# Second expert matrix of two sorted phases: VectorE copy to a slot, or read in place through a TensorE register

## The diff under test

TensorE loads the tile's column into a register of its own and reads the second matrix where it lies, in `region_a` or `region_b`; VectorE's load, copy and the semaphore `w2_ready` go. TensorE waits once per phase until the columns are written. The gated phase (m = 1) computes as before.

```diff
         def sorted_pe(pe, m):
+            W2 = SORTED[m]["widths"][-1]
+            w2 = col(M["region"], M["plan"], "w2" if m != 1 else "w12")
...
             def down(j, s):
                 pe.wait_ge(tile_h, first + j + 2)
-                pe.wait_ge(w2_ready, tile_no(m, 0) - (sorted_tiles(1) if m == 2 else 0) + j + 1)
                 earlier(pe, tile_y, m, j)
+                at = pe.value_load(tile_col[0:1, 1, bass.ds(j, 1)], min_val=0, max_val=(M["n"] - 1) * W2)
                 for fc in range(f):
                     ins = nc.tensor.matmul(ring[:, 2 + s, 0:P], sorted_h[:, s, fc * P:(fc + 1) * P],
-                                           w2t[:, s, fc * P:(fc + 1) * P], start=(fc == 0), stop=(fc == f - 1))
+                                           w2[:, bass.ds(at + fc * P, P)], start=(fc == 0), stop=(fc == f - 1))
...
             T(0, 0, 0)
+            pe.wait_ge(tiles_ready, m + 1)
...
         def sorted_dve(dve, own, c, m):
...
-                at = dve.value_load(tile_col[0:1, 1, bass.ds(j, 1)], min_val=0, max_val=(M["n"] - 1) * W)
-                earlier(dve, tile_down, m, j)
-                g.tensor_copy(w2t[:, s, 0:W], col(M["region"], M["plan"], "w2")[:, bass.ds(at, W)]).then_inc(w2_ready, 1)
```

More of the change, by code:

```diff
@@ L120, in build @@
         w1_ready = sem("w1_ready")
-        w2_ready = sem("w2_ready")
         tile_up = sem("tile_up")
@@ L1314, in sorted_dve @@
             M = MOE[m]
-            J, first, W = sorted_tiles(m), tile_no(m, 0), SORTED[m]["widths"][-1]
+            J, first = sorted_tiles(m), tile_no(m, 0)
             g = nc.vector
```

## The program it belongs to

```python
# layer 0: 14 experts, 128 -> 256 -> 128; layer 3: 8 experts, 128 -> 512 -> 128
one_hot = jax.nn.one_hot(jnp.argmax(logits, axis=-1), E, dtype=xf.dtype)
h = jax.nn.gelu(jnp.einsum('td,edh->teh', xf, w1), approximate=True)
y = jnp.einsum('teh,ehd->ted', h, w2)
out = jnp.einsum('te,ted->td', one_hot, y)
```

## The kernel as it stood

| | before |
|---|---|
| median of 3 runs | 1183.78 us (1182.88 to 1184.36) |
| profiled execution, time | 1182.74 us |
| profiled execution, span | 1180.9 us |
| TensorE matmul busy | 919.8 us (78%) |
| VectorE busy | 749.7 us (63%) |
| ScalarE busy | 593.8 us (50%) |
| GpSimd busy | 414.4 us (35%) |
| mean granted TensorE clock | 0.89 |

### Profiler output for the unedited kernel

How to read it: one execution, slowest core, us unless ns; L and a number is a source line. 1 busy time by engine, 2 the same in 40 slices (tenths; PEclk the granted TensorE clock), 3 DMA queues, 4 the chain that set the end, 5 groups by cost and what they waited for, 6 DMA issues and landing times. The chain is left out here.

```text
span 1180.9 us, 27279 instructions
## 1 busy us (share of the span) xinstructions
PE 919.8 (78%) x9844; PEld 671.4 (57%) x9850; DVE 749.7 (63%) x1772; ACT 593.8 (50%) x984; POOL 414.4 (35%) x631
## 2 busy tenths in 40 slices
PE   4489997945699998912798889869999999971680
PEld 2356555833577768911477677546566565541680
DVE  4589983636788854414555654678999999852340
ACT  1168885413377763310234354438888888860220
POOL 1356620351577704564010000034443344203325
PEclk9589998966799998965899999979999999995795
DMA  9100000323000002313100000000000000000112
GB/s 355 50 15 15 11 2 25 96 63 129 13 25 21 21 5 74 87 52 136 63 0 1 1 0 0 1 1 2 2 2 2 2 2 2 2 1 25 59 56 72
DMA packets 39048, 43.96 MB, mean 37 GB/s; under 512 B 5152, under 2 KB 35616, under 8 KB 38432
## 3 DMA queue, kind: packets, MB, share of 16 engines
q1 hardware_dynamic: 21744, 28.17, 6.8%
q0 software_dynamic: 4096, 8.40, 2.3%
q10 hardware_dynamic: 13104, 5.97, 1.7%
HBM read 28.76 MB, written 13.76 MB: 36 GB/s over the span
## 5 line engine op out<-in xcount | busy, mean ns | idle before, releaser
L904 ACT ACTIVATE work<-ring 128x1024 f32<-128x1024 f32 (+1 forms) x256 | 249.3, 974 | 72.4 <-PE ring L641 50.6
L800 DVE TENSOR_REDUCE mrow<-ring 128x4 f32<-128x1024 f32 x192 | 233.5, 1218 | 33.0 <-PE ring L604 32.9
L674 PE MATMUL bank<-work,Vaug 128*32 128x256 f32 (+1 forms) x2048 | 132.3, 371 | 1.6 <-DVE work L821 1.2
L510 POOL CAST Z<-work 128x512 bf16<-128x512 f32 (+1 forms) x122 | 82.0, 672 | 112.5 <-DVE work L476 86.6
L297 PE MATMUL bank<-maskb,identb 128*128 128x512 bf16 x127 | 36.8, 448 | 83.3 <-DVEq L304 80.7
L586 PE MATMUL ring<-identb,Z 128*128 128x128 bf16 x1024 | 74.3, 231 | 12.7 <-DVE Z L507 12.6
L893 ACT ACTIVATE work<-bank 128x512 bf16<-128x512 bf16 x128 | 76.5, 597 | 11.7 <-PE bank L628 11.6
L674 PEld LDWEIGHTS bank<-work,Vaug 128*32 128x32 f32 x2048 | 64.0, 109 | 31.7 <-issue 3.8
L586 PEld LDWEIGHTS ring<-identb,Z 128*128 128x128 bf16 x1024 | 63.4, 104 | 24.8 <-DVE Z L507 13.8
L297 PEld LDWEIGHTS bank<-maskb,identb 128*128 128x128 bf16 x132 | 13.9, 111 | 105.0 <-POOLq L287 80.1
L513 POOL MEMSET Z<- 128x64 bf16 x29 | 4.5, 156 | 179.5 <-PE bank L628 179.5
(11 more groups left out here) (333 smaller groups left out, 2187.6 us busy)
## 6 DMA issues: line engine op xcount, KB each, us to landing
work<-sorted_in SPq DMA_DIRECT2D x91, 64.0 KB, 1.9
sorted_out<-work ACTq DMA_DIRECT2D x91, 64.0 KB, 1.6
region_b<-in_pack SPq DMA_DIRECT2D x1, 4747.5 KB, 14.2
region_a<-in_pack SPq DMA_DIRECT2D x1, 4242.0 KB, 13.4
region_a<-in_pack SPq DMA_DIRECT2D x1, 3598.0 KB, 14.2
region_b<-in_pack SPq DMA_DIRECT2D x1, 3332.5 KB, 22.4
sorted_in<-z SPq DMA_DIRECT2D x2, 1024.0 KB, 18.4
out<-x SPq DMA_DIRECT2D x1, 1024.0 KB, 6.8
```

The costliest lines, as they stand in the source:

```text
L510: return g.tensor_copy(dst, src.unsqueeze(2).to_broadcast([P, R, count, HD]))
L674: ins = nc.tensor.matmul(bank6[32 * j:32 * j + 32, g * SEQ + from_q:(g + 1) * SEQ], Vaug[:, b % 2, t, 32 * head:32 * head + 32], PT[:, PT_ ...
L800: g.tensor_reduce(mrow[:, p, :], ring[:, s:s + 2, :].rearrange("p h (t n) -> p (h t) n", t=2), AX_X, ALU.max).then_inc(red_done, 1)
L904: g.activation(PT[:, PT_SLOT[p], :].rearrange("p (h n) -> p h n", h=2)[:, :, 0:width], ring[:, s:s + 2, 0:width], ACT.Exp, scale=SC).then_ ...
```

## Forecast, written ahead of the run

TensorE was taken to set the pace in both changed phases. Column loads were to add about 14 us and the vanished copies to return about 6, so +8 us: 1191 us, 1178 to 1205 us eight times in ten, slower at 0.67.

## Measured

New time over old: 1.0112, so slower.

| | before | after |
|---|---|---|
| median | 1182.99 us (6 runs) | 1196.08 us (6 runs) |
| ratio of the times, 95% interval | | 1.0112 (1.0090 to 1.0134) |
| profiled execution, time | 1182.74 us | 1196.71 us |
| profiled execution, span | 1180.9 us | 1194.9 us |
| TensorE matmul busy | 919.8 us | 927.3 us |

A forecast was written before the change was run, and what follows sets the result against it.

The forecast's parts named there:

- TensorE sets the pace in both phases: First and last phase: TensorE busy 36.77 of 40 us and 45.65 of 46 us; VectorE has room in both.
- VectorE's loop held TensorE up in the first phase, and up to about 6 us could come back: First phase: without VectorE's copy and column load, up to 0.24 us a tile, 28 times, at most 6 to 7 us.
- A load takes 0.6 to 0.8 us: TensorE's stream, between up and down matmuls: each tile's column load takes 0.6 to 0.8 us, hidden only behind queued matmuls.
- In the first phase 6 to 11 us stay open: First phase: up matmuls start some 0.5 us before down, leaving 0.2 to 0.4 us of load uncovered, 29 times.
- In the last phase 4 to 7 us stay open: Last phase: twice as many matmuls to hide behind; if TensorE's queue holds only part, 0.2 to 0.3 us uncovered, 23 times.

## Review

### Why the prediction was right, and which terms missed

The kernel was expected to lose about 8 us net and lost 13 (1182.99 to 1196.08 us, ratio 1.0112). **The main cause is the column load that TensorE now does itself for every tile.** The down matmuls, which multiply by the second matrix, stand behind the load in TensorE's stream and start only when its steps are done (steps from 221.3 us, down matmuls at 222.12), and in the first phase there is not enough matmul work under way to cover that. With the column loaded once per phase instead, so that every tile reads the second matrix of the first tile's expert, the kernel took 1179.17 us, faster than the 1182.41 us of the kernel before; with a load per tile put back and its value unused, 1190.69 us (1183.91 before); with its value used, 1196.08. With VectorE's copies kept and only the load added to TensorE's stream, its value unused, it took 1190.91 us against 1182.41. As ratios to the kernel before: 0.9972, 1.0056, 1.0112. So the loads cost about 0.84% (9.9 us), and what comes with using the loaded value, the address steps and any waiting for it, about 0.56% (6.6 us), against 0.28% (3.3 us) that the vanished copies give back; the intervals of the ratios leave 3 to 4 us of doubt on either cost. (By the lengths of the two phases in the traces the shares are 12.0, 5.3 and 3.3 us.)

The way the time went and its cause were foreseen. That the sum came within 5 us is in part luck: the cost in the first phase was forecast at about 8.5 us and was 14.3, while in the last phase 5.5 us were forecast and 3.0 came, so part of the error cancelled; the copies were to give back about 6 us and gave 3.3.

- **TensorE sets the pace in both phases.** Right, but in the first phase it is its stream of instructions and not the array: after the change the array's matmuls are busy for 41.97 of 53.4 us there. Taking 7.7 and 9.5 us of copies off VectorE shortened neither phase by as much: without the loads the first took 39.1 us instead of 42.3, the last 49.4 instead of 49.5.
- **VectorE's loop held TensorE up in the first phase, and up to about 6 us could come back.** The mechanism was right, the term nearly twice too large: 3.2 us came back. The 0.24 us a tile had been counted for 28 tiles. From the seventh tile to the 26th, 0.19 us a tile came back (1.31 to 1.12 us); the first six, most of them at a granted clock of about 0.5 (1.2 GHz), gave nothing back (10.1 and 10.9 us).
- **A load takes 0.6 to 0.8 us.** Right. The chain from its first step to the down matmuls takes 0.8 us, and a second load per tile (1228.34 us, one execution) cost 0.61 us in the first phase and 0.60 us in the last.
- **In the first phase 6 to 11 us stay open.** This term was mis-sized: over the same kernel without the loads, the first phase takes 14.3 us more (53.4 against 39.1), 0.49 us a tile. The forecast let the load hide behind the 0.5 us by which the up matmuls, those of the first matrix, start ahead of the down matmuls. Its own 0.6 to 0.8 us less 0.5 leave 0.1 to 0.3 us a tile, not the 0.2 to 0.4 that it gave; and 29 times 0.4 are 11.6 us, not 11. What it missed: the load's steps start only after up has begun (221.3 against 221.18 us), the address steps, 0.046 us each, were not counted at all (loads without most of them cost 10.3 us), and at the phase's start and end there is nothing to hide behind. The load behind the first activation alone delays the next tile by 1.2 us: the fourth transpose starts 6.5 us after the first, and 5.3 us before the change.
- **In the last phase 4 to 7 us stay open.** Too much: 3.0 us (52.4 against 49.4). In most tiles the eight up instructions cover the load entirely (1.89 us a tile, as before); the loss lies in a few tiles, 1.4 us, and at the phase's start and end, 0.7 us each. With reading in place in the last phase only, the kernel took 1184.29 us against 1182.41 (ratio 1.0016).

Moving the load ahead of the wait for the activation gave 1191.68 us (ratio 1.0074, 1.0045 to 1.0102, against 1.0112). What it saved, 2.2 and 1.6 us by the lengths of the phases, lies mostly at their starts and ends; tiles in the middle of the first phase were no faster (1.70 us on average against 1.67). So it is not the wait in front of the load that matters there. Between the last address step of one tile (222.1 us) and the first step of the next load (222.8 us) 0.7 us pass, in which TensorE's stream has the rest of down, the transpose and up to issue. With 0.8 us of load that makes about 1.5 us, near the 1.53 to 1.87 us that the tiles there take. That the issuing itself takes those 0.7 us fits the runs but was not measured separately.

The Trainium skill, "Perfetto Trace Analysis", section "Sequencer Loop", says that a sequencer pushes engine instructions into a queue and executes control instructions in its own ucode. The trace agrees: the load stands among the issuing rows from 221.3 us on while the up matmuls that started at 221.18 us run. The Trainium skill, "DMA: Bandwidth & Descriptors", section "Latency and other measured facts", gives `tensor_load` a floor of about 600 ns. The instruction's own rows lie below it, at 0.30 to 0.50 us with the change; only a second load per tile with its steps, 0.60 to 0.61 us, comes to that figure.

Open: whether the address steps cost by their number or by waiting for the loaded value (in the first phase the 44 that were gone with a fixed register are 2.0 us at 46 ns each, and 4.0 us were saved); and why the last phase took 52.4 us with copies and unused loads, but 51.1 us with in-place reads and unused loads.

### What to carry to other kernels

A copy on an engine with time to spare costs little (3.3 us in all here); moving its bookkeeping into the stream of the engine that sets the pace costs more (16.5 us). A register load per tile comes near to free there only if the array already has more work queued than the load and the address steps take: with eight up instructions ahead of it (1 us) 0.13 us a tile were lost, with four (0.5 us) 0.49 us. Neither phase here was worth it, as the last gained nothing from losing its copies. Before moving it, add the load alone, unused, to the old kernel: that gives most of the price without the rewrite (1190.91 us here, 8.5 of the 13 us). If the load must stay, put it ahead of the waits: here that took 1191.68 us instead of 1196.08, a gain hardly beyond the noise.

### What the runs showed of the hardware that was not expected

A load with its steps costs TensorE's stream 0.60 to 0.61 us in both phases once nothing covers it (measured with a second load per tile). A matmul whose address hangs on a register that changes per tile needs a step of 46 ns of its own in the issuing stream, 150 of them here; with a fixed register 38 were left. Together with what waits on them the 112 that were gone made 5.3 us over the two phases.
